# Unread products of the identity ahead of the last waits of TensorE for the weight stream, in a decoder layer on eight cores

**Profiler page.** One profiled execution on the slowest core, in us unless ns is written; L12 is line 12 of the kernel. 1 busy time (PEld: TensorE's weight loads), 2 busy tenths in 40 slices (PEclk: granted clock), 3 DMA queues, 4 the chain that ended last, 5 costly groups with the idle time before them and its releaser, 6 DMA issues.

```text
span 132.5 us, 2347 instructions; the slowest of 8 cores (130.6 to 132.5 us)
## 1 busy us (share of the span) xinstructions
PE 101.9 (77%) x978; PEld 61.0 (46%) x978; DVE 41.8 (32%) x119; ACT 27.9 (21%) x69; POOL 13.8 (10%) x30
## 2 busy tenths in 40 slices
PE   0599999999405776969698998886349968778991
PEld 0244543443204414828274947655123927354590
DVE  0400345066940102345353232525002132501152
ACT  0320101052460001021322132321100132132320
POOL 3030000006686000000000000000000000000050
PEclk9999999999995555599999999999975799999998
DMA  3986999999999999999999999999999999999202
GB/s 105 281 251 191 305 320 304 341 349 329 331 326 366 326 356 344 336 339 336 341 336 344 317 341 331 341 329 319 346 324 344 336 341 339 283 254 292 81 0 79
DMA packets 8162, 39.28 MB, mean 296 GB/s; under 512 B 1394, under 2 KB 1778, under 8 KB 4180
## 3 DMA queue, kind: packets, MB, share of 16 engines
q1 hardware_dynamic: 7440, 38.87, 88.9%
q10 hardware_dynamic: 708, 0.22, 0.8%
HBM read 38.82 MB, written 0.26 MB: 295 GB/s over the span
## 4 chain that ended last, share of the span: by engine, by line
PE 47%; DMA 38%; issue 7%; DVE 4%; ACT 1%; DVEq 0%
DMA weights<-chunk 35%; PE bank L581 12%; PE bank L684 8%; PE bank L719 6%; PE bank L574 4%; PE bank L780 3%; DMA w_sb<-w 3%; PE bank L600 3%; PE bank L611 3%; PE bank L606 3%; DVE g_rows L512 2%; PE bank L735 2%; ACT g_turned L383 1%; PE bank L595 1%; PE bank L656 1%
## 5 line engine op out<-in xcount | busy, mean ns | idle before, releaser
L684 PE MATMUL bank<-weights,ctx_tail_sb 128*32 128x128 f32 x512 | 20.2, 302 | 10.1 <-issue 7.7
L684 PEld LDWEIGHTS bank<-weights,ctx_tail_sb 128*32 128x32 f32 x512 | 15.4, 120 | 15.1 <-issue 13.3
L581 PE MATMUL bank<-w_sb 128*128 128x512 f32 x32 | 16.2, 666 | 4.7 <-DMA w_sb<-w 4.7
L719 PE MATMUL bank<-weights,k_turned 128*32 128x512 f32 x64 | 10.8, 732 | 3.1 <-DMA weights<-chunk 3.1
L581 PEld LDWEIGHTS bank<-w_sb 128*128 128x128 f32 x32 | 6.7, 216 | 12.6 <-issue 7.9
L719 PE MATMUL bank<-weights,v_turned 128*32 128x128 f32 (+1 forms) x112 | 9.7, 417 | 3.4 <-DMA weights<-chunk 3.3
L780 PE MATMUL bank<-g_turned,q_turned 128*128 128x128 f32 x64 | 9.8, 302 | 2.1 <-ACT g_turned L383 2.1
L735 PE MATMUL bank<-prob_turned,vo_rows 128*128 128x128 f32 x64 | 11.0, 304 | 0.3 <-ACT vo_rows L392 0.3
L324 POOL TENSOR_TENSOR x_lo<-x_turned,x_hi 128x256 fp32r<-128x256 f32 x2 | 1.5, 736 | 85.0 <-ACT x_hi L416 85.0
L780 PEld LDWEIGHTS bank<-g_turned,q_turned 128*128 128x128 f32 x64 | 8.7, 211 | 3.0 <-ACT g_turned L383 1.8
L735 PEld LDWEIGHTS bank<-prob_turned,vo_rows 128*128 128x128 f32 x64 | 9.1, 209 | 1.8 <-issue 1.2
(11 more groups left out here) (103 smaller groups left out, 105.8 us busy)
## 6 DMA issues: line engine op xcount, KB each, us to landing
weights<-chunk SPq DMA_DIRECT2D x30, 1024.0 KB, 24.7
w_sb<-w SPq DMA_DIRECT2D x4, 512.0 KB, 7.3
weights<-chunk SPq DMA_DIRECT2D x8, 256.0 KB, 23.5
sp_mask<-sparse_mask SPq DMA_DIRECT2D x1, 1024.0 KB, 14.2
ffn_w<-ffn_weight SPq DMA_DIRECT2D x1, 1024.0 KB, 16.8
bias_tail_sb<-bias_tail SPq DMA_DIRECT2D x1, 512.0 KB, 20.6
x_rows<-x SPq DMA_DIRECT2D x1, 256.0 KB, 4.2
out<-gelu_rows SPq DMA_DIRECT2D x2, 128.0 KB, 1.8
```

The costliest lines, as they stand in the source:

```text
L581: mm = pe.matmul(mix_ps[c][:], w12_sb[:, d, 0, cols(c)], w12_sb[:, d, 1, :], start=d == 0, stop=d == DC - 1)
L684: mm = pe.matmul(dst[group_rows(j), 0:P], ctx_of[:, c, :], w[:, c, j, :], start=c == 0, stop=c == DC - 1)
L719: mm = pe.matmul(dst[group_rows(j), at], rows[:, group_rows(j)], w[:, j, of_axis, :], start=True, stop=True)
```

**Old kernel.**

- time, median of 3 executions: 134.26 us (134.21 to 139.19)
- the profiled execution's own time: 134.29 us
- its span, slowest core (core 3): 132.5 us
- spans of cores 0 to 3: 131.9, 130.7, 130.9, 132.5 us
- spans of cores 4 to 7: 130.6, 132.2, 132.3, 130.6 us
- mean granted clock of core 3: 0.907
- busy on core 3: TensorE, VectorE, ScalarE, GpSimd: 77%, 32%, 21%, 10%
- DMA, read from HBM: 38.82 MB, 295 GB/s over the span

**Task.**

```python
x = x + gelu(layernorm(x) @ ((w1 @ w2.T) * sparse_mask) + b2)
h = layernorm(x)
hn = rmsnorm(h) * ln_weight                     # cross attention: 32 heads of 128
q, k, v = hn @ w_q.T, ctx @ w_k.T, ctx @ w_v.T  # each 4096 wide
score = where(mask, q @ k.T + position_bias, -inf)
x = x + h + (softmax(score) @ v) @ w_out.T
h = layernorm(x)
x = x + h @ weight.T + bias + lora(h)           # LoRA by sequence
```

**Change tried.** A new helper multiplies the identity (128 x 128) by itself taken twice (256 columns), in float32, into the first 256 columns of a bank that the next real product overwrites; nobody reads it. TensorE does two such products ahead of the wait for o5 (place 28), one ahead of the wait for v7 (place 29), and two ahead of the wait for the first quarter of o6 (place 30). There are five in all on the fast plan. The last piece, o7, gets none, and the full plan gets none. The waits themselves and the real products stay as they were.

```diff
+            def busy_work(dst):
+                pe.matmul(dst[:, 0:2 * P], ident[:], ident[:].unsqueeze(1).to_broadcast([P, 2, P]), start=True, stop=True)
+
-            def chunk(kind, n, quarter=None):
+            def chunk(kind, n, quarter=None, dst=None):
                 at = place(kind, n)
+                if dst is not None and at >= place("o", CHUNKS - 3) and quarter in (None, 0):
+                    for _ in range({"k": 1, "q": 2, "v": 1, "o": 2}[kind]):
+                        busy_work(dst)
                 if at < len(ORDER) - 2:
                     pe.wait_ge(weights_in[at % RING], 16 * (at // RING + 1))
...
 # project()
-                    w = chunk(kind, n).rearrange("p (c j t) -> p c j t", c=DC, j=4)
+                    w = chunk(kind, n, dst=dst if plan is fast else None).rearrange("p (c j t) -> p c j t", c=DC, j=4)
...
 # by_weights()
-                    w = chunk(kind, n, quarter).rearrange("p (c j t) -> p j c t", c=DC, j=4)
+                    w = chunk(kind, n, quarter, dst if plan is fast and u < plan.units - 1 + (kind == "q") else None).rearrange("p (c j t) -> p j c t", c=DC, j=4)
```

**Predicted.** The arrival of the stream was taken to set the end on the slowest core, core 3. No clock gain, and product delays of 0 to 0.4 us, taken as 0.2 us, gave 134.5 us, range 133.9 to 135.2 us.

**Effect.** The kernel now needs 1.0% more time.

| | before | after |
|---|---|---|
| median of 20 executions each | 136.10 us (134.16 to 139.19) | 136.14 us (135.02 to 143.5) |
| ratio after to before | | 1.0105, 95% interval 1.0075 to 1.0135 |
| profiled execution: time, span of the slowest core (core 3) | 134.29, 132.5 us | 136.54, 134.7 us |

The ratio is taken over undisturbed executions only (no die over 1% behind the other at a lower clock, none over 1.5% above the kernel's fastest), where the change made the kernel about 1% slower, 1.4 us. The 134.26 us that stood ahead of the prediction were three executions of a kernel whose twenty have a median of 136.10 us.

A forecast was written before the change was run, and what follows sets the result against it.

The forecast's parts named there:

- The price of a product: On TensorE, one added product of 256 columns takes an estimated 0.27 us, five 1.3 us as an upper figure.
- The sum: At places 28 to 30, added products set against each core's waits for the stream: slowest core moves 0 to 0.4 us.
- its core 0: Core 0, waiting only 0.32 us for v7, goes from 131.9 to about 132.9 us, 0.4 us over core 3.
- its core 3: Slowest core: waits of 0.83 us before o5 and 1.08 us before o6 take the products; it stays at 132.5 us.
- The forecast of 0 to 0.4 us: How far the end of the slowest core moves with the products at places 28 to 30; 0.2 us was taken.
- The range: Whole kernel time expected between 133.9 and 135.2 us, likeliest 134.5 us; within 2% given chance 0.95.
- No lost clock to win back: At places 28 to 30 the full clock is granted, so keeping TensorE busy there gains nothing.
- The strongest slower way: Clock falls to half where the products stand; they take 2.6 us against core 0's idle time: about 136.0 us, under 2%.

The follow-up runs named there:

- the second comparison: The changed kernel, five products of 256 columns, measured again against the kernel before, beside the half-width one on one chip: ratio 1.0156 (1.0068 to 1.0245).

**Why the prediction was wrong.**

The main cause of the slowdown is the time of the added products themselves. Five of them occupy TensorE for 2.65 us, in front of the last weight pieces, where the core spans say that TensorE has on average only 0.9 to 1.55 us of idle time left; the rest delays the end. With products half as wide (1.60 us) the kernel took 1.0119 of the time before in a first, short series and 1.0031 in a second, with the five as they are 1.0105 and, measured again, 1.0156, with ten (4.81 us) 1.0327. With the same five ahead of an earlier wait, that for q7, it took 0.9981; there idle time and clock that was not lost can both have paid.

- **The price of a product was half of what it is; this is the step that failed.** The prediction took a row of the sum of the attention's output, "x8" in 1.06 us, for eight products of 128 columns at 0.13 us each, and so five products of 256 columns for 1.3 us. The source has a loop over four column blocks there: the row is four products, each float32 product being two records. One product of 128 columns is then 0.27 us by that row, one of 256 columns 0.53 us, and the trace shows 0.53 us. The same slip could be seen without running the change: the profile's page of the kernel before has 64 records of that line against 32 calls in the source, eight units of four blocks.

```profile
L735 PE MATMUL bank<-prob_turned,vo_rows 128*128 128x128 f32 x64 | 11.0, 304 | 0.3 <-ACT vo_rows L392 0.3
```

The Trainium skill, "FP8 and Floating Point Precision", section "TensorE Precision Notes", says that true float32 goes through the array in four passes; by it 256 columns at 2.4 GHz would be 1024 cycles, an estimated 0.43 us. The traces roughly agree: five products in a row, ten records, took 2.26 us ahead of q7, 0.45 us each, and pairs 0.53 us each.

- **The sum had the right form.** It set the products against the waits of each core and saw that a core which the stream does not hold back pays in full. With 2.65 us in place of 1.3 us, its core 0 (131.9 us, one wait of 0.32 us left) ends at 134.2 us, 1.7 us over the former slowest core, or 1.3%, which is between the measured 1.05% and 1.56%; on its core 3 the waits of 2.06 us no longer hide them all either. It asked two of the eight cores; core 6, at 132.3 us with one wait of 0.64 us for a quarter of o6, would by the same sum end at 134.3 us, as late as core 0. The forecast of 0 to 0.4 us came from the halved price.
- **The range stood on three executions.** It was laid around 134.26 us, and the kernel before itself has a median of 136.10 us over twenty: the base alone was 1.8 us off, more than the 1.6 us between the forecast of 134.5 us and the measured 136.14 us. The spread, 134.21 to 139.19 us among three, was known and was not used: a range of 1.3 us could not hold that. The miss in the change itself is 0.2 us against 1.4 us.
- **"No lost clock to win back" was read from one core of one execution and holds for that one.** In the executions that the ratio compares, whatever was won back was less than the cost. In one more execution of the kernel before a core did lose clock at its last pieces, as the section after next shows.
- **The strongest slower way, a clock that falls where the products stand, did not happen.** On core 3 of the changed kernel the full clock is granted from 114.5 us on, and the products run at 0.53 us each. That it was priced at 136.0 us, near the measured 136.14 us, is chance: it doubled a price that was half of the true one.

That the slowest core of the profiled execution was 2.2 us later than before was mostly not the change: a half-clock spell ahead of the first product cost it 1.39 us, and q7 came 0.65 us later. The series of widths and counts, over many executions, is what shows the cause; the pair of traces alone would have suggested another.

**What to carry to other kernels.**

Work that fills a wait costs its own time less the wait, on the core that ends last: measure the price of one such piece by counting calls in the source against records in the trace, before it is set against idle time. Put it where every core waits (here ahead of q7, where the cores waited 0.75 to 2.55 us and five products of 2.26 us cost nothing measurable) and not ahead of the last waits, where a core that is already late has no idle time to give. And when three executions differ by 5 us, neither one pair of traces nor their median is a base for a range of 1 us.

**What was not expected of the hardware.**

Part of the spread of the kernel before is the clock at its very end. In one more execution of it, core 7 waited 1.11 us for a quarter of o6, and some 1 us later the granted clock fell. Its timeline of TensorE, and then the windows of that core (start and end; length; busy us and instructions of TensorE, its weight loads, VectorE, ScalarE and GpSimd; granted clock, DMA share, GB/s):

```profile
119.30 0.43 PE L719 MATMUL bank<-weights,v_turned 128*32 128x128 f32 x8 [1.11 <-DMA weights<-chunk]
119.65 0.49 PE L735 MATMUL bank<-prob_turned,vo_rows 128*128 128x128 f32 x2
...
122.24 0.66 PE L719 MATMUL bank<-weights,v_turned 128*32 128x128 f32 x8
122.82 0.80 PE L735 MATMUL bank<-prob_turned,vo_rows 128*128 128x128 f32 x2
```
```profile
117.00:120.00 3.00, 1.89 (x33) 1.13 (x24) 0.29 (x1) 0.98 (x4) 0.00 (x0) 1.00 0.94 262
120.00:123.00 3.00, 3.00 (x31) 1.54 (x30) 0.33 (x2) 0.32 (x2) 0.00 (x0) 0.62 0.31 115
123.00:126.00 3.00, 3.00 (x22) 1.78 (x23) 0.54 (x2) 0.91 (x3) 0.24 (x1) 0.50 0.00 0
126.00:129.00 3.00, 3.00 (x22) 3.00 (x21) 0.86 (x2) 0.65 (x2) 1.14 (x2) 0.74 0.00 0
```

The groups of o7 took 0.66 and 0.80 us where they take 0.43 and 0.49 us at the full clock; the engine was busy for 1.89 of the 3 us ahead of the fall. The Trainium skill, "TensorE: Matmul & The Clock Gate", section "Part 1: The HAM clock gate (the "warmup" mystery)", says that idleness brings the array's clock down to 1.2 GHz. The trace agrees as to the level, with 0.50 from 123 us on; but the length of one wait does not tell whether the clock falls: with the products ahead of q7, core 1 waited 1.50 us for a quarter of o6 and kept the full clock to its end, and core 3 in the first trace of the kernel before waited 1.08 us for o6 and kept it too.

That core's mean clock was 0.872. Cores with a mean clock of 0.86 to 0.88 stand in 10 of the 55 executions of the kernel before whose core clocks are known, with times of 136.4 to 139.7 us; in 3 of the 12 with all products at q7; and in none of the 49 with products at places 28 to 30 (26 with five, 19 with half-width ones, 4 with ten). None of those ten enters a ratio above. So the products may do something for the clock of the last waits, which would be why the medians over all executions in the first comparison, 136.10 and 136.14 us, are nearly equal where the ratio above is 1.0105. This is not shown: only the one execution above was traced, and a core's mean does not catch every fall. In that same execution core 5 waited 1.13 us for the last quarter of o7, ran at 0.50 from 124 to 126 us, and has a mean of 0.910; and ahead of o7 the change puts no product. In the second comparison the medians over all executions were 135.31 us before and 136.98 us after, so a gain did not pay there. Over all executions on record they are 135.86 us (74 of the kernel before) and 136.21 us (26 of the changed one).
